# The products of h in a fused mLSTM and FFN kernel, each split over the two column halves of TensorE

### What is the reference?

```python
# x + mlstm(layernorm(x), ctx, ctx), then x + 0.5 * ffn(layernorm(x))
D_mat = exp(log_D - max(log_D))                  # causal gates, [head, s, t]
qk = einsum('hsd,htd->hst', qh, kh) / sqrt(DH)
C = qk * D_mat
normalizer = maximum(abs(C.sum(-1)), exp(-max_log_D))
h = einsum('hst,htd->hsd', C / (normalizer + EPS), vh)
...
y = silu(h_norm @ dequant(fc1_q) + fc1_bias)     # 512 -> 2048
z = y @ dequant(fc2_q) + fc2_bias                # 2048 -> 512
out = x + 0.5 * z
```

### What does the change do?

Each product of h is written as two, one for rows 0 to 63 of the result and one for rows 64 to 127. Each half takes 64 columns of `dmat` as weights, on its own half of the array's columns, and the same 65 columns of `vaug` move through both. The inputs, the place of the result and the waits are the same; the instructions of line 1144 double from 1024 to 2048 of each kind.

```diff
                         for pr in range(PR):
                             for e in range(2):
-                                last = pe.matmul(bank[:, e, pr * VW:(pr + 1) * VW], dmat[:, e, pr, :],
-                                                 vaug[:, pr, e * VW:(e + 1) * VW], start=True, stop=True)
+
+                                for r0 in (0, P // 2):
+                                    rh = slice(r0, r0 + P // 2)
+                                    last = pe.matmul(bank[rh, e, pr * VW:(pr + 1) * VW], dmat[:, e, pr, rh],
+                                                     vaug[:, pr, e * VW:(e + 1) * VW], start=True, stop=True)
                         last.then_inc(s_["h_psum"], 1)
```

### What does the profiler show before the change?

How to read it: one execution, slowest core, us unless ns; L and a number is a source line. 1 busy time by engine, 2 the same in 40 slices (tenths; PEclk the granted TensorE clock), 3 DMA queues, 4 the chain that set the end, 5 groups by cost and what they waited for, 6 DMA issues and landing times.

```text
span 1841.6 us, 31238 instructions
## 1 busy us (share of the span) xinstructions
PE 1750.6 (95%) x10724; PEld 1358.6 (74%) x10724; DVE 1344.3 (73%) x2993; ACT 1187.8 (65%) x2072; POOL 1150.1 (62%) x994
## 2 busy tenths in 40 slices
PE   6769999999999999999999999999999999999998
PEld 4557677777778777787777777787777877778776
DVE  3577887777777777777777778777778777777754
ACT  4566766666666666767666676666667666666654
POOL 1348776666757666565666666676676666666654
PEclk7779999999999999999999999999999999999999
DMA  4433231221312122131212213121221312212110
GB/s 135 136 105 118 84 115 47 64 81 46 98 47 83 50 81 81 35 98 58 75 58 81 81 35 98 53 79 60 67 84 41 103 47 64 70 44 68 45 46 24
DMA packets 100029, 132.72 MB, mean 72 GB/s; under 512 B 11440, under 2 KB 44272, under 8 KB 99872
## 3 DMA queue, kind: packets, MB, share of 16 engines
q1 hardware_dynamic: 96000, 130.06, 22.5%
q10 hardware_dynamic: 3872, 0.68, 0.2%
HBM read 97.14 MB, written 33.55 MB: 71 GB/s over the span
## 4 chain that ended last, share of the span: by engine, by line
PE 75%; DVE 9%; ACT 4%; POOL 4%; issue 4%; DVEq 3%; ACTq 1%; POOLq 0%
PE zpsum L989 30%; PE ypsum L974 23%; PE bank L1144 6%; PE bank L1131 3%; PE bank L1105 3%; PE bank L1119 2%; PE bank L1046 2%; PE bank L1079 2%; POOL ybuf L443 1%; POOL ylo L426 1%; PE bank L1070 1%; DVE dmat L767 1%; DVE gate_e L903 1%; PE bank L1024 1%; PE bank L1030 1%
## 5 line engine op out<-in xcount | busy, mean ns | idle before, releaser
L426 POOL TENSOR_TENSOR ylo<-ybuf,yhi 128x512 fp32r<-128x512 f32 x256 | 329.3, 1286 | 297.1 <-ACT yhi L546 296.7
L974 PE MATMUL ypsum<-hhi,w 128*128 128x512 f32 x1024 | 446.1, 436 | 31.2 <-DVE ybuf L747 13.4
L443 POOL TENSOR_TENSOR ybuf<-ybuf,vhalf 128x512 f32<-128x512 f32 x256 | 358.0, 1398 | 75.1 <-DVE vhalf L747 74.7
L989 PE MATMUL zpsum<-w2h,yhi 128*128 128x512 f32 x1024 | 401.5, 392 | 2.5 <-POOL ylo L426 2.5
L974 PE MATMUL ypsum<-hlo,w 128*128 128x512 f32 x1024 | 402.6, 393 | 0.0
L989 PE MATMUL zpsum<-w2l,yhi 128*128 128x512 f32 x1024 | 401.3, 392 | 0.0
L989 PE MATMUL zpsum<-w2h,ylo 128*128 128x512 f32 x1024 | 400.2, 391 | 0.0
L532 ACT ACTIVATE ybuf<-ypsum,b1c,s1c 128x512 f32<-128x512 f32 x256 | 198.4, 775 | 286.3 <-PE ypsum L974 202.8
L747 DVE SCALAR_TENSOR_TENSOR ybuf<-ypsum,s1c,ybuf 128x512 f32<-128x512 f32 x256 | 191.4, 748 | 151.9 <-PE ypsum L974 91.1
L974 PEld LDWEIGHTS ypsum<-hhi,w 128*128 128x128 f32 x1024 | 192.7, 188 | 124.9 <-issue 33.3
L542 ACT ACTIVATE vhalf<-ypsum,s1c 128x512 f32<-128x512 f32 x256 | 176.0, 687 | 139.5 <-PE ypsum L974 138.5
(11 more groups left out here) (161 smaller groups left out, 2662.4 us busy)
## 6 DMA issues: line engine op xcount, KB each, us to landing
vaug<-in_ctx_dram SPq DMA_DIRECT2D x64, 256.0 KB, 3.4
xres<-in_x_dram SPq DMA_DIRECT2D x64, 256.0 KB, 2.7
resid_scratch<-xres SPq DMA_DIRECT2D x64, 256.0 KB, 2.1
rin<-resid_scratch SPq DMA_DIRECT2D x64, 256.0 KB, 4.3
out_dram<-rin SPq DMA_DIRECT2D x64, 256.0 KB, 3.2
xin<-in_x_dram SPq DMA_DIRECT2D x60, 256.0 KB, 2.7
cin<-in_ctx_dram SPq DMA_DIRECT2D x60, 256.0 KB, 2.7
early_x<-in_L_ffn_fc_q_dram SPq DMA_DIRECT2D x16, 256.0 KB, 3.5
```

The source lines that it names most:

```text
L426: pool.tensor_tensor(ylo[:, (u - 1) % YD, :], ybuf[:, (u - 1) % 2, :], yhi[:, (u - 1) % YD, :].bitcast(F32), ALU.subtract).then_inc(ylo_re ...
L443: pool.tensor_tensor(ybuf[:, u % 2, :], ybuf[:, u % 2, :], vhalf[:, :], ALU.add).then_inc(v_ready, 1)
L974: last = pe.matmul(ypsum[k % 2][:, :], w1[:, k, j * P:(j + 1) * P], ht[:, n % 2, k, :], start=ht is hhi, stop=ht is hlo)
L989: last = pe.matmul(zpsum[m][:, :], yt, wt[:, j, :], start=j == 0 and wt is w2h and yt.tensor is yhi[:, 0, :].tensor, stop=j == NJ - 1 and ...
```

### How fast was the old version?

| | |
|---|---|
| median of 3 runs | 1845.37 us (1844.94 to 1846.98) |
| the profiled execution | 1843.41 us |
| its span in the trace | 1841.6 us |
| TensorE matmuls busy | 1750.6 us (95%), 10724 instructions |
| TensorE weight loads busy | 1358.6 us (74%), 10724 |
| VectorE busy | 1344.3 us (73%) |
| ScalarE busy | 1187.8 us (65%) |
| GpSimd busy | 1150.1 us (62%) |
| line 1144, matmuls | 1024, 275 ns each |
| line 1144, weight loads | 1024, 194 ns each |

### Faster or slower?

New time over old: 0.983, so faster.

The kernel takes 1814.22 us (median of 4 runs, 1812.67 to 1815.35) against 1845.15 us before (median of 4), a ratio of 0.983 with a 95% interval from 0.9817 to 0.9844. It is 30.9 us faster. The profiled execution's span fell from 1841.6 to 1811.7 us.

The account below looks back on a forecast made before the run. The prediction took TensorE to set the pace. Saving 0.49 us in each of 64 groups of h gives 31 us; keeping about 28 us after growing waits, it came to 1817 us, range 1811 to 1837 us.

Parts of the forecast that it names:

- TensorE is on the path: Whole kernel: TensorE, busy 97.41 of 100 us mid-span, hardly idles, so nearly all of the 31 us saved shortens the kernel.
- The 3 us that the prediction set aside for growing waits: TensorE's waits for others, 2.6 us in 100, would partly grow; so about 28 us of the 31 were kept.
- The state update, which had column halves in turn already, is the price list for the new form: Line 1079 takes 0.61 us for 16, so 32 products of h cost 1.22 us instead of 1.71, 0.49 us less.
- A narrower load, and a load into one half while the other multiplies: Two possible reasons for the state update's 38 ns a product at line 1079, against 107 ns in h; not told apart.
- The danger that doubled instructions cost more than overlap gives: In h: at line 1105's 65 ns each, 32 take 2.08 us, kernel about 1869 us; chance of slower by over 0.2%: 0.07.

### Why was the prediction right, and which terms were off?

The main cause of the gain is that the weight loads and products of the left and right half of TensorE's columns run at the same time when they are issued in turn. Before, each product of h waited for its own load of 128 columns of weights, and TensorE is the engine that sets the end of the kernel. Each of the 64 groups of h shrank from 2.245 to 1.739 us, measured between the full products around it, and 64 x 0.506 = 32.4 us stand against the 30.9 us by which the kernel became faster (1845.15 to 1814.22 us). The number that shows the cause: with the same 32 half products ordered so that neighbours used the same half, the kernel took 1858.15 us, 44 us more than with the halves in turn.

- **TensorE is on the path, so nearly all of the saving reaches the end.** Right. TensorE's busy time fell by 29.8 us and the span by 29.9; its idle time stayed at 91 us. The 3 us that the prediction set aside for growing waits were not needed; that is most of the distance from its 1817 us to 1814.22.
- **The state update, which had column halves in turn already, is the price list for the new form: 0.61 us for 16, so 1.22 us for 32, 0.49 us less than before.** Right as a sum, with two mis-sized terms that nearly cancel, by luck. From the first half product to the product behind the group it was 1.09 us, not 1.22, so 0.62 us less than before. The reading of the update took in a cost that a group has once, at its two ends, and doubled it. On the other side, the prediction read both forms from their first matmul and so missed what lies ahead of it: 0.09 us by which the first half product starts later after a full one (0.319 against 0.227 us). The two products of fc1 behind the group also stand 0.02 us further apart than before. In sum 0.51 us a group instead of 0.49. The late start could be read before the change: line 1105, which is divided in row halves, began 0.31 us after the product ahead of it.
- **A narrower load, and a load into one half while the other multiplies, would both give that.** The first is wrong as a cause by itself. Half products in the same half came every 54.3 ns in the mean, half of the 108 ns of an undivided product, so twice as many took as long. The second is nearer, but what overlaps is more than a load with a product of the other half. An undivided product had the same steady pitch of 112 ns with its 65 moving columns doubled to 130 (1844.3 us for the kernel), so its load set its pace, and 64 columns less make a load 54 ns shorter in the trace (138 against 192 ns). Two half loads of 54 ns that took turns would need 108 ns for a pair; a pair came every 60 ns, and its two loads started 6 to 9 ns apart, so the loads of the two halves overlap too.
- **The danger that doubled instructions cost more than overlap gives.** It did not come. The products with alternating row halves (line 1105), whose 65 ns each were taken for that case, have weights of 128 columns. A pair of them comes every 112 ns, as often as one undivided product, which fits the width of their loads; the rest of the 65 ns is once more the cost at the end of the group. With h in quarters, 64 instructions instead of 32, the kernel took 1811.07 us, the same within the intervals. There a set of four takes 58 ns, and the 65 moving columns account for it: in other quarters of the kernel before, a set takes 107 ns more for each 128 columns moving, by which 65 take 54 ns as an estimate.

The Trainium skill, "TensorE: Matmul & The Clock Gate", section "LDWEIGHTS (loading the stationary operand)", puts the time of a weight load at its number of columns divided by 1.2 ns, whatever the number of rows; as an estimate from that page, 107 ns for 128 columns and 53 for 64. The traces agree: 108 ns an undivided product and 54.3 ns a half one in the mean, and a load of 64 columns is 54 ns shorter than one of 128.

A fixed price for going into the divided form and out of it was in no term of the prediction. With half of the products of h split, the kernel took 1856.9 us when each group went into that form twice and 1841.8 when it went once, with the same instructions: 0.24 us a visit by these times, 0.29 by the starts of the matmuls. At the ends of the group between full products it shows as 0.09 us in and 0.085 us out. The Trainium skill, "TensorEngine Tiling (Array Packing)", section "Key Properties", says that a change of tiling mode, other than a change of tile, drains TensorE, and that different tiles can load weights and multiply in parallel. The traces agree with both. For the change of mode, the first half load waits until the matmul is due (both at 1004.54 us) where an undivided one had started 0.22 us ahead, and splitting half of the products alone brought only 3.3 us (1841.8 against 1845.13). For the tiles, a pair of left and right half comes every 60 ns, and two neighbours in one half need 109 in the mean.

### What carries over to other kernels?

Where float32 products move few columns and weights of 128 columns change for each of them, look whether the load sets the pace, as it did here with 65 columns moving: compare the pitch with that of a group whose weights are half as wide before counting arithmetic. Splitting the columns pays only if neighbouring instructions use different parts of the array, and only if enough of them stand together, since each visit to the divided form cost 0.2 to 0.3 us here. Read the cost of a group from the start of the last product before it to the second one behind it; a reading from its first matmul misses the entry.

### What was not expected of the hardware?

- Changing only the order of 32 equal instructions moved a group from 1.09 to 1.83 us, and the kernel by some 44 us (1814.22 to 1858.15).
- Doubling the moving columns of an undivided product from 65 to 130 was free: 1844.3 us, ratio 0.9997 (0.9988 to 1.0006).
- Matmuls in different column parts start 5 to 9 ns apart, and four quarters of 32 columns in 58 ns brought nothing measurable over two halves in 60 ns.
